# A graph-attention layer: a new front, with x times W ahead of the first attention and W products cut in halves

## The chip, the cores and the metric

The kernel runs on the 8 NeuronCores of one Trainium2 chip (two dies of four cores). The batch of 128 graphs is split evenly: each core takes 16 graphs of 64 nodes and works alone, with no traffic between cores. The metric is the device time of the slowest core, in microseconds. A core has five engines that run side by side, each through a list of instructions of its own in strict order: PE (TensorE, matrix products into PSUM), DVE (VectorE), ACT (ScalarE), POOL (GpSimd) and SP (SyncE, here only the issue of transfers). They meet by semaphores alone. The order of each list is written out by hand in the kernel.

## The reference

For each of 128 graphs, x is 64 nodes by 256 features, and adj one 64x64 matrix for all. The layer is:

```
Wh   = x @ W[h]                       # 4 heads, 256x256 each
e    = leaky(f1[n] + f2[m], 0.01)     # f1 = Wh @ a[h,:256], f2 = Wh @ a[h,256:]
attn = softmax(where(adj > 0, e, -1e9))
h    = elu(attn @ Wh)                 # heads side by side: 1024 columns
out  = elu(the same layer, one head, W_out 1024x256, a_out)
y    = relu(out @ w1 + b1) @ w2 + b2 + out
result = layernorm(x + (layernorm(y) * gamma + beta))
```

All is fp32. Products that must stay exact are made by three passes of a reduced fp32 type (fp32r): each operand is split into a high part and a low rest, and high x high, high x low and low x high are added in PSUM. Other products run in plain fp32, which the profile shows as two records of one product.

## The kernel before

**Tiling.** Two graphs of 64 nodes fill the 128 partitions of a tile; a core has 8 tiles. Two tiles are a chunk (256 rows), so there are chunks 0 to 3. The softmax of the first layer is worked in units (`UNITS`): tile 0, tile 1, then tiles 2-3, 4-5, 6-7. The second layer and the feed-forward part run in runs (`RUNS`): tiles 0-1, 2-3, 4-5, 6, 7.

**Stages for a chunk.** 1. `score_terms` (L958): f1 and f2 of all heads, from x transposed (`xT`) and the 8 columns W·a (`score_w`). 2. `spread_f2` (diagonal of f2, DVE or POOL), `score_spread` (L991, L992: mask plus f2 on all rows, into PSUM), `scores_1`, `shift_1`, `exp_1`, `softmax_1`: the attention matrix. 3. `att_transpose` (L1000), then its high and low parts by `pt_high` (ACT) and `pt_low` (DVE). 4. `attend` (L1018): Y = attn·x, with x split by `x_high` (ACT) and `x_low` (POOL). 5. `y_high`, `y_low`: the split of Y. 6. `head` (L927 to L929 with Y): Y·W[h], 12 products of 128x256 for each head. 7. `h_exps`, `h_ramp`, `h_high` (ACT), `h_finish` (DVE), `h_low` (POOL): the elu and the split of h. 8. `project` (L927 to L929 with Wo): h·W_out and the two columns W_out·a_out, 6 products for a head and tile. Then come the second attention, the feed-forward part and the two layernorms by runs.

So in this kernel the attention is applied to x first and W after it, in all four chunks.

**Weights.** `score_w` comes for heads 0 and 1 from DVE (`score_weights_v`, with a spread over all partitions by PE, L936) and for heads 2 and 3 from PE (`score_weights`, L946, on a transposed copy of W). W_out·a_out is made as rows (`wo_rows`, L968), copied by ACT and transposed into columns (`wo_columns`, L978).

**Loads.** All loads are issued by SP, in the order of its list: a, small vectors, W of head 0, the transposed W of heads 2 and 3 (512 KB), W of head 1, xT of chunk 0, adj, W_out transposed (1 MB), xT of chunk 1, x of chunk 0 (two halves of 64 partitions), xT of the other chunks, W of heads 2 and 3, W_out (1 MB), x of chunk 1, and the rest.

**What sets the order around the change.** Each engine waits at its list's head. On ACT, `x_high(1)`, which waits for the load of x of chunk 1, stands ahead of `pt_high(0)`, which chunk 0 needs. On PE, `attend(0, ...)` stands behind `wo_columns`.

## Time and profile before

| what | value |
|---|---|
| time, median of 3 runs (lowest to highest) | 135.78 us (134.98 to 136.2) |
| profiled execution: span of the slowest core, core 1 | 133.5 us (cores: 130.0 to 133.5) |
| PE / PEld / DVE / ACT / POOL busy | 82 / 69 / 71 / 55 / 48 % of the span |
| read from HBM, written | 8.83 MB, 1.05 MB |
| instructions | 1984 |

The page gives the profiled execution by its span, from the first instruction to the last; it lists no separate device time for it. The median of the runs lies 2.3 us above that span (135.78 - 133.5). Busy shares are means over stages that have different limits: the first 42 us are loads and short steps, then comes a stretch of dense products to about 113 us, and then a tail of short steps. PEclk is the clock granted to PE.

### The profile page before, as it was taken

Reading aid. Unit: us, or ns where it says so; the run is one execution under the profiler, and the core shown is the slowest. Engines: PE = TensorE matmul, PEld = TensorE weight load, DVE = VectorE, ACT = ScalarE, POOL = GpSimd, SP = SyncE. Lnnn points to the kernel's source line nnn. Section 1 sums busy time; section 2 is a strip of 40 time slices with the busy share of each in tenths; the row PEclk is TensorE's granted clock in tenths of the full one; section 3 lists DMA queues with packets and bytes.
Section 4 is the critical chain, followed back from the end, with each engine's and each line's share of the span. In section 5 each row is a group of like instructions: output and inputs, shape, how many; then the busy total and the mean of one; then the engine's idle time right before and its main releaser. Section 6 shows DMA issues by size and latency. Waiting matters only on the chain.

```text
span 133.5 us, 1984 instructions; the slowest of 8 cores (130.0 to 133.5 us)
## 1 busy us (share of the span) xinstructions
PE 108.8 (82%) x684; PEld 91.7 (69%) x684; DVE 95.4 (71%) x236; ACT 73.9 (55%) x140; POOL 64.5 (48%) x55
## 2 busy tenths in 40 slices
PE   3836559909697999998999999999997999999400
PEld 1146554402394999986999999999996899687300
DVE  5055206996678975999899943599983488989990
ACT  3021003150839899987988697876669924734000
POOL 2033003780796967999954211690252772224540
PEclk9999999995959999999999999999999999999985
DMA  0899999988997000000000000000020000020004
GB/s 8 168 266 285 123 237 312 221 172 206 218 214 192 32 0 0 5 2 0 0 0 5 0 0 0 0 5 0 0 81 0 0 5 2 0 79 0 0 0 157
DMA packets 5083, 10.00 MB, mean 75 GB/s; under 512 B 721, under 2 KB 3025, under 8 KB 4818
## 3 DMA queue, kind: packets, MB, share of 16 engines
q1 hardware_dynamic: 5074, 9.88, 30.7%
q8 instruction: 5, 0.08, 0.3%
q14 instruction: 4, 0.03, 0.1%
HBM read 8.83 MB, written 1.05 MB: 74 GB/s over the span
## 4 chain that ended last, share of the span: by engine, by line
PE 24%; DVE 19%; issue 16%; SPq 13%; DMA 10%; ACT 8%; POOL 6%; DVEq 0%; POOLq 0%; ACTq 0%
DMA place_x<-in_x_nodes 10%; SPq L193 6%; PE ps L927 5%; PE ps L928 4%; PE ps L929 4%; PE ps L1018 4%; POOL h_lo L267 3%; SPq L196 3%; DVE xr L809 2%; ACT x_hi L350 2%; DVE st L751 2%; DVE xr L796 2%; DVE diag L706 2%; DVE place_Wot L786 2%; POOL place_x L276 1%
## 5 line engine op out<-in xcount | busy, mean ns | idle before, releaser
L267 POOL TENSOR_TENSOR h_lo<-h_full,h_hi 128x512 fp32r<-128x512 f32 x16 | 20.4, 1289 | 16.5 <-ACT h_hi L350 16.5
L927 PE MATMUL ps<-Y_hi,W_hi 128*128 128x256 f32 x64 | 19.0, 297 | 1.0 <-DVE Y_lo L695 0.8
L927 PE MATMUL ps<-Wo_hi,h_hi 128*128 128x258 f32 x64 | 19.6, 306 | 0.0
L928 PE MATMUL ps<-Wo_lo,h_hi 128*128 128x258 f32 x64 | 18.1, 283 | 0.0
L929 PE MATMUL ps<-Wo_hi,h_lo 128*128 128x258 f32 x64 | 18.1, 282 | 0.0
L929 PE MATMUL ps<-Y_hi,W_lo 128*128 128x256 f32 x64 | 18.0, 282 | 0.0
L928 PE MATMUL ps<-Y_lo,W_hi 128*128 128x256 f32 x64 | 18.0, 281 | 0.0
L700 DVE SCALAR_TENSOR_TENSOR h_full<-h_full,ps 128x512 f32<-128x512 f32 x16 | 10.8, 685 | 9.4 <-ACT h_full L413 9.4
L247 POOL TENSOR_TENSOR x_lo<-place_x,x_hi 128x1024 fp32r<-128x1024 f32 x4 | 9.5, 2394 | 15.2 <-PE ps L992 10.6
L927 PEld LDWEIGHTS ps<-Y_hi,W_hi 128*128 128x128 f32 x64 | 12.1, 188 | 2.3 <-issue 1.9
L350 ACT ACTIVATE x_hi<-place_x 128x1024 fp32r<-128x1024 f32 x4 | 4.1, 1056 | 15.0 <-DMA place_x<-in_x_nodes 15.0
L927 PEld LDWEIGHTS ps<-Wo_hi,h_hi 128*128 128x128 f32 x64 | 12.1, 189 | 0.3
L928 PEld LDWEIGHTS ps<-Y_lo,W_hi 128*128 128x128 f32 x64 | 12.1, 188 | 0.3 <-issue 0.2
L928 PEld LDWEIGHTS ps<-Wo_lo,h_hi 128*128 128x128 f32 x64 | 12.2, 190 | 0.1
L929 PEld LDWEIGHTS ps<-Wo_hi,h_lo 128*128 128x128 f32 x64 | 12.1, 189 | 0.0
L929 PEld LDWEIGHTS ps<-Y_hi,W_lo 128*128 128x128 f32 x64 | 12.1, 188 | 0.0
L413 ACT ACTIVATE h_full<-h_full,ones 128x512 f32<-128x512 f32 x16 | 11.4, 722 | 0.4
L408 ACT ACTIVATE h_full<-ps 128x512 f32<-128x512 f32 x16 | 9.4, 596 | 3.8 <-PE ps L929 3.4
L350 ACT ACTIVATE Y_hi<-ps 128x1024 fp32r<-128x1024 f32 (+1 forms) x10 | 8.4, 854 | 3.8 <-PE ps L1018 2.5
L350 ACT ACTIVATE h_hi<-h_full 128x512 fp32r<-128x512 f32 x16 | 9.8, 624 | 0.8 <-DVE h_full L700 0.7
L292 POOL TENSOR_TENSOR rs<-ve,half 128x2 f32<-128x2 f32 (+1 forms) x5 | 3.6, 719 | 13.1 <-DVE ve L761 13.1
L958 PEld LDWEIGHTS ps<-score_w,place_xT 128*128 128x128 f32 x32 | 5.5, 259 | 6.2 <-DMA place_xT<-in_x_cols 3.1
(110 smaller groups left out, 282.1 us busy)
## 6 DMA issues: line engine op xcount, KB each, us to landing
place_x<-in_x_nodes SPq DMA_DIRECT2D x8, 256.0 KB, 13.5
place_W<-in_W SPq DMA_DIRECT2D x4, 256.0 KB, 12.5
place_Wot<-in_W_out_t SPq DMA_DIRECT2D x1, 1024.0 KB, 10.6
place_Wo<-in_W_out SPq DMA_DIRECT2D x1, 1024.0 KB, 20.4
xr<-in_x_rows SPq DMA_DIRECT2D x1, 1024.0 KB, 13.5
out<-xr SPq DMA_DIRECT2D x3, 256.0 KB, 2.5
place_Wt<-in_W_t SPq DMA_DIRECT2D x1, 512.0 KB, 6.3
place_xT<-in_x_cols SPq DMA_DIRECT2D x2, 256.0 KB, 10.9
```

The source lines that it names most:

```text
L193: sp.dma_start(x_sb[d * N:(d + 1) * N, c * G:(c + 1) * G], x_nodes[:, c * G:(c + 1) * G]).then_inc(s_x[c], 16)
L247: g_.tensor_sub(x_lo[:, c % 2], x_sb[:, c * G:(c + 1) * G], x_hi[:, c % 2].bitcast(F32)).then_inc(xsplit_lo, 1)
L267: g_.tensor_sub(h_lo[:, h], h_full[:, h], h_hi[:, h].bitcast(F32)).then_inc(h_lo_s, 1)
L350: return s_.activation(dst, src, ACT.Copy)
L408: s_.activation(h_full[:, h], ps[:, h], ACT.Exp).then_inc(h_exp, 1)
L413: s_.activation(h_full[:, h], h_full[:, h], ACT.Relu, bias=ones[:, 0:1], scale=-1.0).then_inc(h_min, 1)
L700: v_.scalar_tensor_tensor(h_full[:, h], h_full[:, h], -1.0, ps[:, h], ALU.mult, ALU.max).then_inc(h_elu, 1)
L927: mm(place, a_hi, b_hi, start=first and i == 0, stop=False)
L928: mm(place, a_hi, b_lo, start=False, stop=False)
L929: ins = mm(place, a_lo, b_hi, start=False, stop=last and i == n - 1)
L958: ins = mm(ps[:, TERM_BANKS[c], k:k + HD * 2], xT[:, c, ft, t * P:(t + 1) * P], score_w[:, ft], start=ft == 0, stop=ft == FT - 1)
L1018: ins = mm(place, xs[:, c % 2, 2 * t + b, ft * P:(ft + 1) * P], att1T[:, (c * T + t) % (2 * T), :, n], start=i == 0, stop=i == 1)
```

## The change

Chunk 0 changes its order of operations: x·W[h] is made first (`first_product`, 12 products of 128x256 for a head, from a split of xT), copied to SBUF (`xw_copy`), and the attention applied after it in plain fp32 (`first_attend`, 16 products of 128x128). Chunk 0 needs then neither x by nodes nor its split, nor a split of its attention, nor of Y; its attention matrices are held as blocks in a zeroed tile (`att0T`). Chunks 1 to 3 keep their order.

- `score_w`: DVE makes three heads (rows of a are picked and spread by PE from a split of a), PE the last one.
- W_out·a_out: 16 direct products (`wo_column`) in place of rows, copies and transposes.
- Softmax of units 0 and 1: f1 is added by PE, ACT scales by 0.01, DVE takes the maximum of both, and ACT subtracts the row's maximum as the bias of four exponentials.
- `head` becomes `head_high(c, h, ft)` and `head_low`, `project` becomes `project_high` and `project_low`: the same products, but those with a high part may run before the low part is there. They are placed singly in PE's list.
- Loads: adj, the small vectors and W of head 0 are one transfer; each x of a chunk is one transfer (and x of chunk 0 is not loaded by nodes); half as much transposed W; rows are laid out so that a partition's part is contiguous. The order is new; a comes by ACT's queue.
- The lists of all engines are written anew; in the tail the `keep_warm` products are gone.

```diff
-            a_spread()
-            score_weights()
-            score_terms(0)
...
+            score_weights_last()
+            warm_early(1)
+            warm_scores(1)
+            first_product(0)
+            first_product(1)
             score_terms(0)
             score_terms(1)
             score_spread(0)
             score_spread(1)
...
+            first_product(2)
+            score_spread(2)
             score_terms(2)
-            score_spread(2)
+            score_terms(3)
             att_transpose(0)
-            wo_rows(1, 0)
+            first_product(3)
+            first_attend(0, 1)
+            wo_column(0)
             att_transpose(1)
...
+            first_attend(0, 0)
+            first_attend(0, 2)
+            wo_column(1)
+            first_attend(1, 0)
+            first_attend(1, 1)
+            first_attend(0, 3)
+            wo_column(2)
+            first_attend(1, 2)
+            first_attend(1, 3)
+            wo_column(3)
+            att_transpose(2)
+            wo_column(4)
+            wo_column(5)
             score_spread(3)
+            wo_column(6)
+            wo_column(7)
             attend(1, 0, 0)
+            attend(1, 1, 0)
+            project_high(0, 0, 0)
+            project_high(0, 1, 0)
...
+            def first_product(h):
+                pe.wait_ge(wsplit_lo, h + 1)
+                pe.wait_ge(xt0_lo_s, 1)
+                if h < HD - 1:
+                    pe.wait_ge(scorew_out, h + 1)
+                else:
+                    pe.wait_ge(xw_out, 1)
+                for t in range(T):
+                    place = ps[:, XW_BANKS[h], t * O:(t + 1) * O]
+                    for ft in range(FT):
+                        n = slice(t * P, (t + 1) * P)
+                        mm(place, xT0_hi[:, ft, n], W_hi[:, h, ft], start=ft == 0, stop=False)
+                        mm(place, xT0_hi[:, ft, n], W_lo[:, h, ft], start=False, stop=False)
+                        ins = mm(place, xT0_lo[:, ft, n], W_hi[:, h, ft], start=False, stop=ft == FT - 1)
+                ins.then_inc(xw_done, 1)
+            def first_attend(t, h):
+                pe.wait_ge(xw_out, HD if h == 0 else h + 1)
+                pe.wait_ge(*pt_read(t))
...
+                for ot in range(OT):
+                    k = ot * ROWS + t * P
+                    ins = mm(ps[:, h, k:k + P], xw[:, t, h, ot * P:(ot + 1) * P], att0T[:, t, h], start=True, stop=True)
+            def wo_column(k):
+                if k == 0:
+                    pe.wait_ge(s_wot, 16)
...
+                for ot in range(OT):
+                    ins = mm(ps[:, BOOT, WO_COLS + 2 * k:WO_COLS + 2 * k + 2], Wot_sb[:, ot, k * P:(k + 1) * P], ao_sb[:, ot],
```

**ACT, ahead of chunk 0's attention.** Here `att1T` and `att0T` are the copies of the transposed attention, `place_x` x by nodes, `h_full` first x·W and then h. Before:

```order
L350 ACTIVATE x_hi<-place_x 128x1024 [waits load_x0]
L350 ACTIVATE W_hi<-place_W 128x2x256 [waits load_w2]
L350 ACTIVATE W_hi<-place_W 128x2x256 [waits load_w3]
L380 ACTIVATE place_Wt<-place_Wt 128x256 [waits shifted_v]
L350 ACTIVATE wo_row<-ps 2x512 [waits worow_done]
L350 ACTIVATE x_hi<-place_x 128x1024 [waits load_x1]
L350 ACTIVATE att1T<-ps 64x2x128 [waits pt_done]
```

Of the change:

```order
L396 ACTIVATE h_full<-ps 128x512 [waits xw_done]
L396 ACTIVATE Wo_hi<-place_Wo 128x2x256
L396 ACTIVATE att0T<-ps 64x2x64 [waits pt_done,zero]
L396 ACTIVATE h_full<-ps 128x512 [waits xw_done]
L396 ACTIVATE x_hi<-place_x 128x1024 [waits load_x1]
L435 ACTIVATE e_all<-e_all 128x512 [waits shifted_v]
L396 ACTIVATE x_hi<-place_x 128x1024 [waits load_x2]
L476 ACTIVATE h_full<-ps 128x512 [waits h_done] x2
```

The copy of chunk 0's attention has moved ahead of every split of x by nodes; the splits for chunks 1 and 2 stand between it and the first exponentials of the elu.

**PE, from the attention of chunk 0 to its first product with it.** Before:

```order
L1000 MATMUL ps<-ident,place_Wt 128x128 [waits scaled]
L968 MATMUL ps<-place_Wot,small_sb 2x512
L958 MATMUL ps<-score_w,place_xT 128x8 [waits load_xt_rest]
L978 MATMUL ps<-ident,wo_row 128x2 [waits f_out,worow_out]
L1018 MATMUL ps<-att1T,x_hi 128x4x64 [waits worow_out,f_out,xsplit_lo,pt_lo]
```

Of the change:

```order
L1072 MATMUL ps<-ident,e_all 128x128 [waits scaled]
L1087 MATMUL ps<-W_hi,xT_hi 128x256 [waits xw_out,xt0_lo,wsplit_lo]
...
L1102 MATMUL ps<-att0T,h_full 128x128 [waits zero,pt_first0,xw_out]
L1102 MATMUL ps<-att0T,h_full 128x128
L1041 MATMUL ps<-place_W,place_Wot 128x2 [waits f_out,load_w0,load_wot]
L1041 MATMUL ps<-place_W,place_Wot 128x2
L1072 MATMUL ps<-ident,e_all 128x128 [waits scaled]
L1072 MATMUL ps<-ident,e_all 128x128
L1102 MATMUL ps<-att0T,h_full 128x128 [waits zero,pt_first0,xw_out]
```

Products with W now stand ahead of the attention, and the first product that waits for the load of W_out transposed (`load_wot`) stands ahead of the second tile's transposes (L1072).

**SP, the loads in the middle of the list.** Before:

```order
L205 DMA place_Wot<-in_W_out_t 128x2048
L206 DMA place_xT<-in_x_cols 128x512
L193 DMA place_x<-in_x_nodes 64x1024 x2
L208 DMA place_xT<-in_x_cols 128x1024
L196 DMA place_W<-in_W 128x2x256 x2
L211 DMA place_Wo<-in_W_out 128x8x256
L193 DMA place_x<-in_x_nodes 64x1024 x2
```

Of the change:

```order
L230 DMA place_W<-in_W 128x512
L247 DMA place_Wo<-in_W_out 128x2048
L238 DMA place_x<-in_x_nodes 128x1024
L235 DMA place_xT<-in_x_cols 128x512 x2
L251 DMA place_Wot<-in_W_out_t 128x2048
L238 DMA place_x<-in_x_nodes 128x1024 x2
```

W of all heads and W_out now come ahead of x by nodes, and W_out transposed behind them.

## Rows read from the trace of the kernel before

**Rows 1.** The page's part 2: the span in 40 slices of 3.34 us.
```profile
PE   3836559909697999998999999999997999999400
PEclk9999999995959999999999999999999999999985
```

**Rows 2.** Stretches in us: busy time of each engine (instructions), granted clock, DMA share, GB/s.
```profile
0.00:10.00 10.00, 5.04 (x11) 2.49 (x11) 3.40 (x17) 2.17 (x3) 1.97 (x7) 1.00 0.60 147
10.00:20.00 10.00, 5.82 (x27) 5.64 (x28) 2.82 (x14) 0.37 (x1) 1.27 (x1) 1.00 0.94 216
20.00:30.00 10.00, 6.78 (x22) 2.89 (x22) 8.75 (x17) 3.43 (x6) 6.07 (x4) 1.00 1.00 235
```

**Rows 3.** The chain that ended last, in time: start us, us, what.
```profile
19.42 13.77 DMA place_x<-in_x_nodes
33.21 1.06 ACT x_hi L350
...
37.18 2.87 PE ps L1018 x12
...
42.55 0.36 PE ps L927
```

**Rows 4.** PE in time: start, us, line, out<-in [idle before <-releaser].
```profile
37.70 0.41 PE L1018 MATMUL ps<-att1T,x_hi 128*128 128x256 f32 x1
37.91 0.41 PE L1018 MATMUL ps<-att1T,x_lo 128*128 128x256 f32 x1
...
57.76 0.39 PE L927 MATMUL ps<-Y_hi,W_hi 128*128 128x256 f32 x1 [0.21 <-DVE Y_lo L689]
57.98 0.28 PE L928 MATMUL ps<-Y_lo,W_hi 128*128 128x256 f32 x1
58.10 0.28 PE L929 MATMUL ps<-Y_hi,W_lo 128*128 128x256 f32 x1
...
112.56 0.28 PE L929 MATMUL ps<-Wo_hi,h_lo 128*128 128x258 f32 x1
```

**Rows 5.** PE in time again: plain fp32 products and transposes.
```profile
18.30 1.87 PE L958 MATMUL ps<-score_w,place_xT 128*128 128x8 f32 x8 [3.02 <-DMA place_xT<-in_x_cols]
...
20.19 1.06 PE L992 MATMUL ps<-diag,block_ones 128*128 128x256 f32 x2
...
24.47 1.06 PE L958 MATMUL ps<-score_w,place_xT 128*128 128x8 f32 x8
...
25.99 1.02 PE L992 MATMUL ps<-diag,block_ones 128*128 128x512 f32 x2
30.06 0.69 PE L1000 MATMUL ps<-ident,place_Wt 128*128 128x128 f32 x2 [3.05 <-DVE place_Wt L679]
...
45.67 0.66 PE L1000 MATMUL ps<-ident,place_Wt 128*128 128x128 f32 x4
...
119.13 1.05 PE L1097 MATMUL ps<-place_xT,w_sb 128*128 128x128 f32 x8
```

**Rows 6.** ACT in time: a split of W, then the elu of chunk 0.
```profile
9.74 0.63 ACT L350 ACTIVATE W_hi<-place_W 128x512 fp32r<-128x512 f32 x1 [1.81 <-DMA place_W<-in_W]
...
44.24 0.60 ACT L408 ACTIVATE h_full<-ps 128x512 f32<-128x512 f32 x1 [0.48 <-PE ps L929]
44.87 0.72 ACT L413 ACTIVATE h_full<-h_full,ones 128x512 f32<-128x512 f32 x1
...
46.93 0.61 ACT L350 ACTIVATE h_hi<-h_full 128x512 fp32r<-128x512 f32 x1
47.45 1.19 ACT L350 ACTIVATE att1T<-ps 64x512 fp32r<-64x512 f32 x2
```

**Rows 7.** DVE in time beside POOL.
```profile
22.42 2.30 DVE L663 SCALAR_TENSOR_TENSOR ml<-mx 128x4 f32<-128x4 f32 x1
27.03 0.15 DVE L663 SCALAR_TENSOR_TENSOR ml<-mx 128x4 f32<-128x4 f32 x1
22.34 2.36 POOL L247 TENSOR_TENSOR x_lo<-place_x,x_hi 128x1024 fp32r<-128x1024 f32 x1 [10.63 <-PE ps L992]
```

More of the change, by code:

```diff
@@ L162, in count_of, with shifts_of, split_count, steps_1 @@
             return sems[u in on_pool], sum((v in on_pool) == (u in on_pool) for v in range(u + 1))
+        def shifts_of(u):
+            return shifted[u in POOL_SHIFTS], sum((v in POOL_SHIFTS) == (u in POOL_SHIFTS) and v not in ACT_SHIFTS for v in range(u + 1))
+        def split_count(c):
+            return c
+        def steps_1(u, n):
+            return sum(2 if v in F1_ON_PE else 3 for v in range(u)) + n - (u in F1_ON_PE)
+        def pt_read(u):
+            return (pt_first[u], 4) if u < T else (pt_lo, 2 * (u - T + 1))
         def run_tiles(j):
@@ L921, in _ @@
             mm = nc.tensor.matmul
-            def three(place, pairs, first=True, last=True):
-                n = len(pairs)
-                for i, ((a_hi, a_lo), (b_hi, b_lo)) in enumerate(pairs):
-                    mm(place, a_hi, b_hi, start=first and i == 0, stop=False)
-                    mm(place, a_hi, b_lo, start=False, stop=False)
-                    ins = mm(place, a_lo, b_hi, start=False, stop=last and i == n - 1)
-                return ins
-            def a_spread():
-                pe.wait_ge(s_arow, 16)
-                for h in range(VH):
-                    mm(ps[:, h], block_ones[0:1, 0:1].broadcast_to([1, P]), a_row_sb[:, h].rearrange("p w o -> p (w o)"), start=True, stop=True).then_inc(arow_done, 1)
@@ L1037, in project, with project_low @@
                 elif h == 0:
-                    pe.wait_ge(wosplit_lo, HD)
-                    pe.wait_ge(pt_lo, 2 * (UNIT_BANKS.index(4 + t) + 1))
+                    pe.wait_ge(wocols_lo, 1)
+                    pe.wait_ge(*pt_read(UNIT_BANKS.index(4 + t)))
+                if c == 0:
+                    pe.wait_ge(wosplit_lo, h + 1)
+                pe.wait_ge(h_hi_s, HD * c + h + 1)
+                place = ps[:, 4 + t, 0:WC]
+                for i, n in enumerate(project_rows(t)):
+                    mm(place, h_hi[:, h, n], Wo_hi[:, h * OT + i], start=h == 0 and i == 0, stop=False)
+                    mm(place, h_hi[:, h, n], Wo_lo[:, h * OT + i], start=False, stop=False)
+            def project_low(c, t, h):
                 pe.wait_ge(h_lo_s, HD * c + h + 1)
-                n = [slice(i * ROWS + t * P, i * ROWS + (t + 1) * P) for i in range(OT)]
-                ins = three(ps[:, 4 + t, 0:WC], [((h_hi[:, h, n[i]], h_lo[:, h, n[i]]), (Wo_hi[:, h * OT + i], Wo_lo[:, h * OT + i]))
-                                                 for i in range(OT)], first=h == 0, last=h == HD - 1)
+                for i, n in enumerate(project_rows(t)):
+                    ins = mm(ps[:, 4 + t, 0:WC], h_lo[:, h, n], Wo_hi[:, h * OT + i], start=False, stop=h == HD - 1 and i == OT - 1)
                 if h == HD - 1:
@@ L1115, in ffn_out, with warm_early, warm_scores, warm_y @@
                 ins.then_inc(ff_done, 1)
+            def warm_early(n):
+                pe.wait_ge(s_const_v, 2)
+                for i in range(n):
+                    mm(ps[:, 5, 0:P], block_ones, block_ones, start=True, stop=True)
+            def warm_scores(n):
+                pe.wait_ge(s_const_v, 2)
+                for i in range(n):
+                    mm(ps[:, 3, 0:P], block_ones, block_ones, start=True, stop=True)
+            def warm_y(n):
+                pe.wait_ge(*pt_read(1))
+                for i in range(n):
+                    mm(ps[:, 4, 0:P], block_ones, block_ones, start=True, stop=True)
             def keep_warm(n):
@@ L1212, in _ @@
[L1212 to L1214 removed]
+            project_low(2, 0, 2)
+            project_high(2, 1, 0)
+            project_low(2, 0, 1)
+            head_high(3, 1, 0)
+            project_high(2, 0, 1)
+            head_high(3, 0, 0)
+            head_high(3, 1, 1)
+            head_high(3, 0, 1)
+            project_high(2, 0, 3)
+            project_low(2, 1, 0)
+            att2_transpose(1)
+            project_high(2, 0, 2)
+            project_low(2, 1, 2)
@@ L1284 @@
         per_core.append(dict(
-            in_x_nodes=laid(own.transpose(1, 0, 2)),
-            in_x_cols=laid(rows.reshape(tiles // T, T * P, FT, P).transpose(3, 0, 2, 1)),
+            in_x_nodes=laid(_np.concatenate([own.reshape(tiles // T, -1, N, F).transpose(0, 2, 1, 3)[1:]] * 2, axis=1)),
+            in_x_cols=laid(rows.reshape(tiles // T, T * P, FT, P).transpose(0, 3, 2, 1)),
             in_x_rows=laid(rows.transpose(1, 0, 2)),
```

841 lines of the change are left out of this document (466 added, 375 removed).

## The prediction, as written before the result

> **What bounds the kernel now.** I read the slices of the page first. PE is busy in few tenths of a slice at the start and in 9 or more of nearly every slice from the fourteenth on; the granted clock falls in the tenth and the twelfth slice and stays full after that until the tail [rows 1]. So there are three stages: a front to about 42 us, a dense stretch, and a tail after about 113 us. The chain of waits tells what ends the front: the load of x of chunk 1 lands at 33.2 us, ACT then splits it (1.06 us), and only behind that come chunk 0's attention copies and its products, until the first product with W starts at 42.55 us [rows 3]. The copies of chunk 0 wait for a load that chunk 0 does not need, since ACT's list is strict. In the dense stretch one product of 128x256 follows another after 0.12 us [rows 4], which is PE's own pace. There, time comes only from fewer products or an earlier start.
>
> The yardstick is the first W product of chunk 1 at 57.76 us; the last dense product is at 112.56 us [rows 4], and from the yardstick to the end of the span lie 133.5 - 57.76 = 75.7 us. The change does not alter what must be done after the yardstick. So I work out when the changed kernel reaches it. The sum is made against the profiled span of 133.5 us; the median of the runs lies 2.3 us above it, and I add that at the end.
>
> **Part 1: from the loads to the second tile's transposes.** Call the moment at which PE can start them A. Three things can set it.
>
> (a) PE's own list. Its first step with data is the score weights of the last head, which needs 0.82 MB of loads. At the 147 GB/s of the first stretch [rows 2] that is 5.6 us. Before, W of head 1 needed 1.06 MB (7.2 us by the same rate) and landed at 9.74 [rows 6], 2.5 us later; with that lag the step starts at 8.1. Then, from the rows: 4 fp32 products on a slow PE 1.9 (the row at 18.30, [rows 5]); 24 products for two heads of x·W, half of them at the slow 0.21 and half at 0.12 [rows 4], 3.9; 8 fp32 products of the score terms at the warm price, 2 x 1.06 [rows 5]; two spreads, each now with one more fp32 product of 256 columns, as long as one of 512 (1.02 [rows 5]) plus 0.2 for the mask, 2.4; third head 1.4; third spread 1.2; other terms 2.1; two transposes 0.3 (four took 0.66, [rows 5]); fourth head 1.4; a first pair of attention products 0.5 (four fp32 products of 128 columns took 1.05 [rows 5]); one column pair 0.5. Sum 17.7, and 0.1 for each of some ten waits: A = 26.8.
>
> (b) The softmax. Before, 8.8 us passed from the end of the first spread (20.19 + 1.06) to the first transpose at 30.06 [rows 5]. The new one has fewer steps on DVE; I keep the 8.8 as its upper end. The first spread ends at about 17.2 in list (a), so the transposes come by 26.0 at the latest instead of 23.1, and A is 29.7 at most.
>
> (c) The load of W_out transposed, which the first column product waits for. With it 5.02 MB are in; before it was 2.4. By the rates [rows 2] 3.63 MB are in at 20 us and the rest at 25.9. Before, x of chunk 1 (5.82 MB, 29.3 us by the rates) landed at 33.2 [rows 3], 3.9 late. With that lag it lands at 29.8, and A is 30.3. This is an upper end: transfers of 1 KB and 256 B pieces are gone.
>
> I take **A = 28.5**, the middle of 26.8 and 30.3, since (b) and (c) are upper ends. For the lower end I allow 26.
>
> One rule weighs on (b). The same instruction on a 128x4 tile took 2.30 us while POOL worked and 0.15 at another time [rows 7]. I count five steps of this kind in the new softmax of units 0 to 2 (the diagonals and the scalings) and let half of them be hit once by a POOL step of 1.3 us: 3.2 us, which lies inside the 8.8. The Trainium skill, "SBUF — State Buffer", section "Who interferes with whom", says that a VectorE instruction with two SBUF inputs and a GpSimd instruction that reads SBUF exclude each other for the whole instruction. Taken in full, with every one of the five hit, it is 6.5 us, 3.3 more, and the time would be 127.8. The 2.30 row agrees that this happens; how often is not shown.
>
> **Part 2: from A to the yardstick.** PE has left: two transposes 0.3; fourteen attention products of 128 columns 3.7; fourteen column products, 0.265 each, 3.7; four transposes 0.7; one spread 1.2; chunk 1's sixteen attention products 1.9; chunk 0's 48 products with W_out, 5.8. That is 17.3. Beside it ACT has the elu of chunk 0: 0.60 + 0.72 + 0.61 for a head and 1.19 for the next attention [rows 6], 8.9 for all, and about 2 for the split of Y. It starts about 2.4 after A, so Y of the first half is split at about A + 12.5; PE is never short of products for long, and this step costs nothing as long as ACT is not held by the loads of x for chunks 1 and 2, which stand in its list ahead of the elu. I add 0.7 for the first wait: 18.0. The yardstick falls at 28.5 + 18.0 = 46.5 instead of 57.76, a gain of **11.3 us**. Where it comes from: chunk 0's 48 W products (5.8) are made while the loads run, its splits of x, attention and Y are gone, and x of chunk 1 is out of its way. What is late next is the load of W_out transposed.
>
> **Part 3: after the yardstick.** The number of products is the same. The halves of the W products let PE go on where it waited for a low part. The slices show 9 tenths or more [rows 1], so in the 54.8 us at most 5.5 were idle; I take half, 2.7, as what the new order may win or lose, and nothing for the likeliest. The tail has the same steps in nearly the same order; I put nothing for it. The warming products left out there are a few tenths of PE time at a place where DVE sets the pace.
>
> **Sum.** Span 133.5 - 11.3 = 122.2; with 2.3, **124.5 us**.
>
> **The rivals.**
>
> 1. *The wait for W_out transposed takes the place of the wait for x, and the clock falls in it.* For it: PE stands in strict order behind the first column product, from about 25.3 to 29.8; before, PE was idle 3.05 us ahead of 30.06 [rows 5], the granted clock read 5 tenths in the slice that follows [rows 1], which is the level of 1.2 GHz, and the attention products took 0.21 instead of 0.12 [rows 4]. Against it: larger pieces may land sooner. A is 30.3, and 6.8 us (two slices) at half pace lose about 3: 124.5 + 1.8 + 3 = 129.3.
>
> 2. *The front is ready earlier and the new order fills the gaps.* For it: all three limits of A but (a) are upper ends. A = 26, and 2.7 won after the yardstick: 124.5 - 2.5 - 2.7 = 119.3.
>
> 3. *PE is held below full clock through the whole dense stretch, and it is slower.* From A to the last dense product PE has 18.0 + 54.8 = 72.8 us. To be slower by over 1% (137.1) needs 12.6 us more, so a mean granted clock under 72.8 / 85.4 = 0.85. For it: the change puts more products, sooner, on all eight cores at once. Against it: before, the slices of the dense stretch read 9 tenths or more throughout [rows 1], with PE just as dense. At a mean of 0.8 it would be 124.5 + 18.2 = 142.7. The Trainium skill, "TensorE: Matmul & The Clock Gate", Part 1, tells of a current limiter that takes a die to 13/16 of the clock under dense products on three or more of its cores; by it the time would be 141.3. The rows here speak against it.
>
> 4. *The earlier front does not reach the end*: another engine sets the dense stretch, and 10 of the 11.3 us come back as waits. ACT needs about 11 us for a chunk's elu and splits, by [rows 6], PE 18 (54.8 / 3), so I see no such engine. About 135.
>
> **The numbers.** Forecast 0.52, rival 1 0.22, rival 2 0.20, rival 3 0.03, rival 4 0.03. The range reaches to both ends of A and of the order's part, and takes in rivals 1 and 2: 119 to 129.5. About 1% is what a measurement of this kernel can tell from no change. Faster by over 1% hold the forecast and rivals 1 and 2, 0.94; no change rival 4, 0.03; slower rival 3, 0.03.
>
> **What would show it.** Right: the first transposes of the second tile at 26 to 30 us, the first W product of chunk 1 at 44 to 49 us, and 73 to 78 us from there to the end. Rival 1: a wait of PE for the load of W_out transposed, and half clock in the slice behind it. Rival 3: a granted clock below full between 50 and 100 us. Wrong in another way: ACT waiting for x of chunk 2 ahead of the elu while PE is idle, or a stretch after the yardstick that is more than 3 us longer or shorter than 75.7.

## The result, and the profile after

The changed kernel takes 116.97 us (median of 4 runs, 116.27 to 118.07) where the kernel before takes 135.38 (median of 4, 134.76 to 136.2): a ratio of 0.861, 95% interval 0.854 to 0.867. The prediction said 124.5 with a range of 119 to 129.5. The sign was right; the gain, 18.4 us, is larger than the range allowed. Some executions of any of these kernels are slowed by a lower granted clock on one die or on single cores; the ratios leave them out, the medians of times do not.

In the profiled execution (118.07 us, span 116.3) core 3 is the slowest: its granted clock was 0.50 from 10.2 to 13.6 us, and it is 1.6 to 2.5 us behind the other seven. So stages are read from core 0 (span 114.7) and only the page is core 3's. The page, as [rows 1] of before; the last row counts packets by size:

```profile
span 116.3 us, 2106 instructions; the slowest of 8 cores (113.8 to 116.3 us)
PE   5969999998999999999999999999999999885300
PEclk9997699999999999999999999999999999999985
GB/s 99 205 247 364 287 364 311 342 355 200 0 0 6 0 3 0 0 6 0 0 0 0 0 6 0 0 6 0 92 1 0 0 0 6 6 0 0 90 0 180
DMA packets 3195, 9.23 MB, mean 79 GB/s; under 512 B 360, under 2 KB 624, under 8 KB 2800
PE 68%; DVE 15%; DMA 6%; issue 4%; ACT 4%; SPq 1%; POOL 1%; DVEq 0%
```

PE reads 9 tenths from the fourth slice on (one slice reads 8), where in [rows 1] that began at the fourteenth, and the loads (GB/s) are over after ten slices (29 us). The last line divides the chain that ended last by engine: 68% of the span is TensorE itself. The first three rows below are the three stretches of [rows 2] (last number: GB/s; the one ahead of it but one: granted clock), core 0:

```profile
0.00:10.00 10.00, 8.38 (x45) 8.08 (x46) 5.56 (x30) 3.81 (x6) 3.01 (x10) 1.00 0.78 208
10.00:20.00 10.00, 9.93 (x76) 9.15 (x75) 6.82 (x23) 5.97 (x17) 6.63 (x7) 1.00 0.96 323
20.00:30.00 10.00, 9.54 (x81) 9.16 (x82) 8.11 (x18) 9.09 (x18) 6.30 (x5) 1.00 0.81 276
37.00:92.50 55.50, 55.22 (x417) 52.74 (x418) 42.64 (x87) 41.68 (x82) 32.66 (x24) 1.00 0.02 6
92.68:114.70 22.02, 11.90 (x63) 9.13 (x62) 17.17 (x69) 5.68 (x17) 6.48 (x9) 0.89 0.10 37
```

208, 323 and 276 GB/s stand against 147, 216 and 235 in [rows 2], which is another core; over all cores it is 192 to 220, 313 to 327 and 264 to 288 against 109 to 176, 216 to 267 and 210 to 263. The fourth row is the dense stretch: PE is busy 55.2 of 55.5 us at a granted clock of 1.00. The fifth is the tail, with VectorE (third engine) busy 17.2 of 22.0. The marks of the prediction, from the time line of PE on core 0 (start, duration, line, count, idle time ahead of it with its cause):

```profile
7.97 1.05 PE L1017 MATMUL ps<-place_W,W_last_t_sb 128*128 128x2 f32 x8 [0.22 <-DMA W_last_t_sb<-in_W_last_t]
8.88 0.47 PE L1237 MATMUL ps<-block_ones 128*128 128x128 f32 x2
9.33 0.36 PE L1087 MATMUL ps<-W_hi,xT_hi 128*128 128x256 f32 x1
12.28 1.84 PE L1031 MATMUL ps<-score_w,place_xT 128*128 128x8 f32 x16
13.98 0.27 PE L1059 MATMUL ps<-mask_b,ident_b 128*128 128x256 bf16 x1
17.58 1.02 PE L1064 MATMUL ps<-diag,block_ones 128*128 128x512 f32 x2
18.44 1.85 PE L1031 MATMUL ps<-score_w,place_xT 128*128 128x8 f32 x16
20.14 0.42 PE L1072 MATMUL ps<-ident,e_all 128*128 128x128 f32 x2
22.47 0.51 PE L1041 MATMUL ps<-place_W,place_Wot 128*128 128x2 f32 x4
22.83 0.42 PE L1072 MATMUL ps<-ident,e_all 128*128 128x128 f32 x2
92.68 0.73 PE L1160 MATMUL ps<-Wo_hi,h_lo 128*128 128x258 f32 x4
```

The score weights of the last head start at 7.97, the second tile's transposes (A of the prediction) at 22.83, and the last four dense products at 92.68 (the fourth at about 93.0). On the other cores except core 3, A lies between 21.6 and 22.7. From the first column product (22.47 here) to the 92.68 row it is 70.1 to 70.2 us on all eight cores, core 3 too. So on these cores what moves the front moves the end by the same amount, and the experiments below are read by that: where the column product starts, and how long the stretch behind it is.

### The profile page after: what moved, and what is told of

Its sections match the earlier page's. It is cut to its first block, busy times and chain, and to the rows that moved or that the text cites. A ratio compares the mean times of both kernels' runs of the same rounds, so it can differ in the third digit from the quotient of the medians.

```text
span 116.3 us, 2106 instructions; the slowest of 8 cores (113.8 to 116.3 us)
## 1 busy us (share of the span) xinstructions
PE 103.4 (89%) x734; PEld 96.2 (83%) x734; DVE 86.0 (74%) x230; ACT 72.2 (62%) x148; POOL 61.4 (53%) x56
## 2 busy tenths in 40 slices
DMA packets 3195, 9.23 MB, mean 79 GB/s; under 512 B 360, under 2 KB 624, under 8 KB 2800
## 4 chain that ended last, share of the span: by engine, by line
PE 68%; DVE 15%; DMA 6%; issue 4%; ACT 4%; SPq 1%; POOL 1%; DVEq 0%
PE ps L1160 6%; PE ps L1154 6%; PE ps L1155 6%; DMA W_last_t_sb<-in_W_last_t 6%; PE ps L1116 5%; PE ps L1127 4%; PE ps L1128 4%; PE ps L1135 4%; PE ps L1102 4%; PE ps L1229 3%; PE ps L1213 3%; PE ps L1064 3%; PE ps L1031 3%; DVE xr L888 3%; PE ps L1041 3%
## 5 line engine op out<-in xcount | busy, mean ns | idle before, releaser
L1127 PE MATMUL ps<-Y_hi,W_hi 128*128 128x256 f32 x48 | 12.6, 290 | 0.0
L1160 PE MATMUL ps<-Wo_hi,h_lo 128*128 128x258 f32 x64 | 12.5, 297 | 0.0
L1128 PE MATMUL ps<-Y_hi,W_lo 128*128 128x256 f32 x48 | 12.2, 282 | 0.0
L322 POOL TENSOR_TENSOR place_x<-place_x,rows_sb 128x512 f32<-128x512 f32 (+1 forms) x5 | 5.6, 1113 | 12.5 <-DVE place_x L819 7.4
L1127 PEld LDWEIGHTS ps<-Y_hi,W_hi 128*128 128x128 f32 x48 | 9.1, 189 | 0.3 <-issue 0.2
L1213 PE MATMUL ps<-place_xT,w_sb 128*128 128x256 f32 (+1 forms) x40 | 8.0, 342 | 0.8 <-ACT place_xT L396 0.8
L1229 PE MATMUL ps<-w_sb,place_W 128*128 128x256 f32 x32 | 7.9, 385 | 0.2 <-ACT place_W L532 0.2
L281 POOL TENSOR_TENSOR W_lo<-place_W,W_hi 128x512 fp32r<-128x512 f32 x4 | 4.3, 1093 | 6.8 <-ACT W_hi L396 6.8
L1135 PE MATMUL ps<-Y_lo,W_hi 128*128 128x256 f32 x48 | 7.8, 287 | 0.0
L1213 PEld LDWEIGHTS ps<-place_xT,w_sb 128*128 128x128 f32 x40 | 6.3, 190 | 1.8 <-ACT place_xT L396 1.3
## 6 DMA issues: line engine op xcount, KB each, us to landing
place_x<-in_x_nodes SPq DMA_DIRECT2D x3, 512.0 KB, 15.3
```

The lines of the kernel that those rows point to most:

```text
L1127: mm(place, W_hi[:, h, ft, o], Y_hi[:, ft, h], start=ft == 0 and ot == 0, stop=False)
L1128: mm(place, W_lo[:, h, ft, o], Y_hi[:, ft, h], start=False, stop=False)
L1135: ins = mm(place, W_hi[:, h, ft, o], Y_lo[:, ft, h], start=False, stop=ot == OT - 1 and ft == FT - 1)
L1160: ins = mm(ps[:, 4 + t, 0:WC], h_lo[:, h, n], Wo_hi[:, h * OT + i], start=False, stop=h == HD - 1 and i == OT - 1)
L1213: ins = mm(ps[:, RUN_BANKS[j], ft * n:(ft + 1) * n], w1_sb[:, ot, ft * P:(ft + 1) * P], oT[:, r, ot], start=ot == 0, stop=ot == OT - 1)
L1229: ins = mm(ps[:, RUN_BANKS[j], i * O:(i + 1) * O], h1[:, t, ft], w2_sb[:, ft], start=ft == 0 and not SUM_ON_PE[j], stop=ft == FT - 1)
```

## The experiments

All times are medians; "after" is 116.97. **Theory:** the front is TensorE's own list, run without a wait from 8 us on, and each of its 15 us goes to the end one to one; it can be so since the loads come sooner than they did. **Rivals:** the gain is the load of x taken out of ScalarE's list (the prediction's headline); the loads would have been hidden anyway; the halves of the products or the warming products make it.

### Was the load of x the price of the old front?

In the kernel before:

```
 ACT:  exp_1(1); pt_high(0); pt_high(1); ...; first_y_high(1, 1);
+      x_high(1)          # stood ahead of pt_high(0)
 POOL: spread_late_f2(3); spread_late_f2(4); less_max(2);
+      x_low(1)           # stood ahead of spread_late_f2(3)
```

> The kernel before, with one thing changed: the split of x of chunk 1 (on ScalarE and on GpSimd) stands behind the copies of chunk 0 instead of ahead of them. Theory: in the kernel before TensorE is done with the second tile's transposes only at 33.2 us, and ScalarE is freed by the load at 34.3, so taking the load out of the way is worth 1 to 2 us and no more: 133.5 to 134.5 us. The gain of the change then comes from the rest. Rival (what the prediction named as what ended the front): the wait for x of chunk 1 is the front's price, and 3 us or more go: under 132.5 us.

Measured: 139.4 us, slower by 3.2% (ratio 1.032, interval 1.020 to 1.043). Both theories missed the sign, and the chain of waits of the slowest core, core 2, says why (start, duration):

```profile
32.27 1.79 PE ps L968 x2
34.07 1.81 PE ps L958 x8
35.88 0.94 PE ps L978 x8
42.34 2.40 POOL x_lo L247
44.74 5.91 POOL Wo_lo L240 x4
50.64 1.23 POOL h_lo L267
```

The load is gone from the front of this chain, and PE's own slow fp32 steps fill the place to 36.8 us: chunk 0's attention starts at 36.81 instead of 37.18. These are two cores of two executions (the 37.18 of [rows 3] is on core 1), and cores differ by more than that: the attention starts at 33.5 to 37.1 us on the eight cores before and at 31.8 to 37.7 here, with a median of 34.5 in both. The kernel before has a direct measure, TensorE's own wait ahead of the last step in front of the attention. On its slowest core (`wo_row` is the copy that stands on ScalarE behind the split of x):

```profile
36.41 0.77 PE L978 MATMUL ps<-ident,wo_row 2*128 2x2 f32 x8 [1.19 <-ACT wo_row L350]
```

So the 13.77 us of the chain in [rows 3] made TensorE wait for 1.2 us there; on two more cores this wait is 1.5 and 2.1 us, and on five there is none. Then, in this run, x's split, moved back on GpSimd, pushes the low parts of W_out and h behind it, and TensorE waits 1.9 us for those until 52.01 (1.9 on all eight cores). The edit brought this cost in, so the time of this run does not weigh the load alone. The chain names who came last, not by how much.

### What the early arrival of W_out transposed is worth

In the changed kernel, on SP's queue:

```
 load_xt(3)
-sp.dma_start(Wot_sb, W_out_t)
 load_x(2); load_x(3); ...; sp.dma_start(rows3_sb, rows3)
+sp.dma_start(Wot_sb, W_out_t)
```

> The changed kernel with the load of W_out transposed issued last of all, behind the feed-forward weights, the rows and x. It then lands at about 29 us instead of 20.7. Theory: TensorE's list is strict, so it waits at the first column product, which it reaches at about 22 us, for some 7 us, and the whole kernel moves by that: 123 to 125 us. Rival 1 of the prediction adds half clock behind the wait: 126 to 128 us. Rival: the work behind has slack to take the wait up: under 120 us.

Measured: 127.0 us, 10.0 more, as rival 1 had it. PE's wait, and the windows behind it (columns as above), on core 6:

```profile
30.65 1.01 PE L1041 MATMUL ps<-place_W,place_Wot 128*128 128x2 f32 x4 [8.60 <-DMA place_Wot<-in_W_out_t]
```

```profile
26.00:32.00 6.00, 1.35 (x7) 1.35 (x8) 0.00 (x0) 0.00 (x0) 2.73 (x2) 0.52 0.30 116
32.00:38.00 6.00, 6.00 (x36) 6.00 (x36) 3.01 (x8) 2.10 (x4) 0.00 (x0) 0.63 0.00 0
38.00:44.00 6.00, 5.92 (x48) 5.49 (x49) 3.78 (x7) 5.67 (x12) 2.89 (x3) 1.00 0.01 3
```

This is rival 1 of the prediction, made on purpose. The column product starts at 28.7 to 30.8 us on the eight cores instead of 21.3 to 24.3, and the granted clock is 0.52 and 0.63 in the two windows behind the start of the wait, so for the most part at the level of 1.2 GHz; from there to the last dense products it is 72.3 to 73.4 us instead of 70.2, so half clock costs 2 to 3 us (the prediction had put 3). Nothing takes the wait up.

### Why the loads were not late

Three kernels undo properties of the loads' layout, a fourth two of these edits together. W in pieces of 1 KB (all of one load still in one stretch of device memory; x by columns, W_out and the last head's W likewise):

```
-sp.dma_start(W_raw[:, h], W[h - 1])                            # W[h] is [P, FT, O]
+sp.dma_start(W_raw[:, h], W[h - 1].rearrange("f p o -> p f o"))  # W[h] is [FT, P, O]
```

> The changed kernel with the loads of W (heads 1 to 3), of W of the last head transposed, of x by columns and of W_out in pieces of 1 KB instead of 2 to 8 KB; the bytes, the order of the loads and all other work are the same. Theory: the loads came sooner than predicted because the pieces are larger. W of heads 1 and 2 then lands 2 us later than the 8.5 to 9 us of the changed kernel, all loads end at 35 us or later instead of 29, and the time is 119 to 121 us. Rival: the rate does not hang on the pieces; the loads end at 28 to 30 us and the time stays at 116.5 to 117.5 us.

Pieces apart, as before (the pieces of W are then 1 KB too; those of x by columns stay at 2 KB):

```
-sp.dma_start(W_raw[:, h], W[h - 1])
+sp.dma_start(W_raw[:, h], W[:, :, h])        # W is [P, FT, HD, O]
-sp.dma_start(xT[:, c], x_cols[c])
+sp.dma_start(xT[:, c], x_cols[:, c])         # x_cols is [P, CHUNKS, FT, ROWS]
```

> The changed kernel with W of heads 1 to 3 and x by columns laid in device memory as in the kernel before: each load then takes pieces of 1 KB (W) or 2 KB (x) that lie 4 or 8 KB apart, where in the changed kernel all of one load lies in one stretch. Theory: of the 9 us by which the loads came sooner than predicted, the size of the pieces explains only part (1 KB pieces ended them 1.5 us later), and their being in one stretch the larger part; then W of heads 1 and 2 land 2 us or more later, all loads end after 32 us, and the time is 119 to 122 us. Rival: the layout does nothing, and the time stays at 116.5 to 117.6 us.

x in halves, as before (each half is read in pieces of 4 KB that lie 16 KB apart, so this undoes more than the halves):

```
-sp.dma_start(x_sb[:, c * G:(c + 1) * G], x_nodes[c - 1])
+for d in range(2):
+    sp.dma_start(x_sb[d * N:(d + 1) * N, c * G:(c + 1) * G], x_nodes[:, c * G:(c + 1) * G])
```

> The changed kernel with x of chunks 1 to 3 loaded as in the kernel before, in two loads of 64 partitions each, both from the same rows; bytes are the same. Theory: loads of 64 partitions run at a lower rate, all loads end at 31 to 34 us instead of 29, and since x of chunk 1 stands ahead of W_out transposed, that one lands 2 to 3 us later, TensorE waits for it at the first column product, and the time is 118 to 120.5 us. Rival: halves cost nothing and the time stays at 116.5 to 117.6 us.

And the last two together:

> The changed kernel with both undone: W and x by columns in pieces that lie apart, and x of chunks 1 to 3 in two loads of 64 partitions from the same rows. Theory: the prediction's limit (c) was right for loads laid as before, and it is the new layout that took it away; W_out transposed lands at 26 to 30 us on the slowest core, TensorE waits for it or for x by columns, half clock follows, and the time is 124 to 129 us (the prediction's rival 1 said 129.3). Rival: the two overlap, and it is no worse than the worse of them alone: 120 to 123 us.

Measured: 119.9 us (1 KB pieces; ratio 0.879, interval 0.864 to 0.894), 122.5 (apart; 119.8 to 124.4), 120.8 (halves; ratio 0.884, 0.878 to 0.890), 123.3 (apart and halves: ratio 0.902, interval 0.890 to 0.913). The first column product starts at 22.0 to 24.2, 22.3 to 29.8, 22.2 to 24.1 and 21.8 to 26.9 us on the eight cores. By the theories all loads were to end at 35 us or later (1 KB), after 32 (apart) and at 31 to 34 (halves). They end at about 29 to 30, 28 to 33 and 29 to 31 us on the eight cores, so the times came out nearer to the forecasts than the reasons did. The slowest core waits for a load in each, and these are the rows of PE: pieces of 1 KB on core 3, apart on core 4, halves on core 5:

```profile
24.08 0.61 PE L1041 MATMUL ps<-place_W,place_Wot 128*128 128x2 f32 x4 [1.13 <-DMA place_Wot<-in_W_out_t]
```

```profile
21.44 1.06 PE L1031 MATMUL ps<-score_w,place_xT 128*128 128x8 f32 x8 [1.74 <-DMA place_xT<-in_x_cols]
```

```profile
24.06 0.61 PE L1042 MATMUL ps<-place_W,place_Wot 128*128 128x2 f32 x4 [1.57 <-DMA place_Wot<-in_W_out_t]
```

A wait of 1.6 us can be dear: on that core with halves the clock fell behind it, and from the column product to the last dense products it takes 73.0 us instead of 70.2. Its windows:

```profile
20.00:24.00 4.00, 2.49 (x20) 2.16 (x19) 3.34 (x8) 3.75 (x9) 0.45 (x1) 1.00 0.98 227
24.00:28.00 4.00, 3.94 (x21) 3.94 (x22) 2.54 (x7) 1.09 (x2) 4.00 (x4) 0.57 1.03 274
```

SP's queue is held as well. Its rows on core 4, in the changed kernel, with pieces apart, and (the first step only) with 1 KB pieces:

```profile
5.26 1.19 SPq L235 DMA_DIRECT2D place_xT<-in_x_cols  x2
6.50 0.43 SPq L251 DMA_DIRECT2D place_Wot<-in_W_out_t  x1
```

```profile
7.83 3.96 SPq L235 DMA_DIRECT2D place_xT<-in_x_cols  x2
11.82 1.28 SPq L251 DMA_DIRECT2D place_Wot<-in_W_out_t  x1
```

```profile
7.59 2.51 SPq L235 DMA_DIRECT2D place_xT<-in_x_cols  x2
```

On this core W_out transposed takes 14.4 us from issue to landing in the changed kernel and 15.3 with pieces apart, so it lands at 20.9 and at 27.1: 5.3 of the 6.2 us pass ahead of its issue. Core 4 is the extreme case. With pieces apart the two issues of x take 2.7 to 4.8 us on three cores and 1.1 to 1.5 on five, where the changed kernel has 1.0 to 1.5; with 1 KB pieces in one stretch they take 1.9 to 2.9 on all eight. So the distance between pieces is not shown to be the cause, and their number alone does not order the runs either (3579 packets apart, 5115 with 1 KB pieces, 3195 in the changed kernel). What holds the queue is not settled.

What follows: each edit costs. Whether the costs add up is open. The rival's word, no worse than the worse alone, fits the medians (122.5 and 120.8, together 123.3), but the four runs with pieces apart reach from 119.8 to 124.4, and the lowest runs are nearer to a sum: 3.6 and 3.2 us above the lowest of the changed kernel, together 5.6. The landing of W_out transposed, median of the eight cores, looks like a sum too: 21.1 us in the changed kernel, 23.3 apart, 22.6 in halves, 25.2 with both. The theory's 124 to 129 us was too long. With both it lands at 21.6 to 25.8 us. The prediction's rates gave 25.9 for loads laid as before, without any lag; the 3.9 us of lag that it added were wrong, and the new layout brings the landing forward by another 4.

### What warm products at the start are worth

```
-warm_early(1); warm_early(1); warm_scores(1); ...   # ten products in all; the expectation says twelve
 a_spread()
 score_weights_last()
 first_product(0)
```

> The changed kernel without the twelve products that warm TensorE before and between its first steps. Theory: the prediction's sum for TensorE's list was too long because it priced the first steps at half clock; without the warm products the granted clock falls to half in the first 14 us or so, the 24 products of the first two heads take 0.21 instead of 0.12 us each (2.2 us more), the fp32 products about 1 us more, and the time is 118.5 to 120.5 us. Rival: the first 12 us are set by the loads and the splits, and the time stays at 116.5 to 117.5 us.

Measured: 118.7 us (ratio 0.878, interval 0.870 to 0.886): 1.7 more, as the theory said. On three cores nothing changes (column product at 21.6 to 22.0), on the other five it starts at 22.8 to 24.8; core 2 is the worst, 24.83:

```profile
7.34 1.87 PE L1017 MATMUL ps<-place_W,W_last_t_sb 128*128 128x2 f32 x8 [0.94 <-DMA W_last_t_sb<-in_W_last_t]
9.07 0.56 PE L1087 MATMUL ps<-W_hi,xT_hi 128*128 128x256 f32 x1
9.64 0.41 PE L1089 MATMUL ps<-W_hi,xT_lo 128*128 128x256 f32 x1
14.33 2.15 PE L1031 MATMUL ps<-score_w,place_xT 128*128 128x8 f32 x16
```

```profile
9.00:14.30 5.30, 5.30 (x25) 5.30 (x26) 1.82 (x12) 1.81 (x4) 3.67 (x4) 1.00 0.99 300
```

Score weights and 24 products take 1.73 and 5.26 us at the slow pace of 0.21, against 0.91 and 2.95 in the changed kernel; the prediction had 1.9 and 3.9 (half of them slow). It summed the front as if the warming products were not there. The theory's "granted clock falls to half" is wrong in its word: the window's row reads 1.00 while the pace is half.

### What the dense stretch holds

Extra products, then the halves joined, then the tail's warming products put back:

```
+for _ in range(4 if ft == 0 and ot == 0 else 0):
+    mm(place, W_hi[:, h, ft, o], Y_hi[:, ft, h], start=True, stop=True)
```

> The changed kernel with 48 more products of 128x256 in the dense stretch: the first W product of each head of chunks 1 to 3 is made four more times into the same place, which the real one then clears. Theory: TensorE's pace sets the stretch, so each costs 0.12 us, 5.7 us in all; but VectorE, which has a backlog of the layer norms when the last dense product is done, catches up meanwhile, so the tail gives back up to 1 us: 121.5 to 122.8 us. Rival: part of the dense stretch waits for another engine and the extra products fall into its waits: under 120.5 us.

```
-head_high(2, 0, 0) ... head_high(2, 0, 1) ... head_low(2, 0)   # apart, others between
+head_high(2, 0, 0); head_high(2, 0, 1); head_low(2, 0)          # at head_low's place; W_out alike
```

> The changed kernel with the halves joined again: all six or twelve products of a head (W or W_out) stand together on TensorE, at the place where the last half stood; nothing else is moved. Theory: from the first tiles on, TensorE was 3.0 us quicker to the last dense product than predicted, of which about 1.7 us are fp32 steps that were priced too high and about 1.3 us the halves, which fill the waits for low parts; joined, TensorE waits 1.3 to 4 us more, 118 to 121 us. Rival: the halves are worth nothing, 116.5 to 117.5 us.

```
 att2_transpose(4)
+keep_warm(1)
 attend_2(4)
+keep_warm(2)
 out_transpose(4)
```

> The changed kernel with the three warming products of the kernel before put back into the tail (one ahead of the last attention of layer 2, two ahead of the last transposes). Theory: the tail is set by VectorE, 17.3 of its 22 us busy, and the time does not move by more than 0.4 us: 116.5 to 117.4 us. Rival: the tail grew by 1.0 us since TensorE falls to half clock without them: 116 us or less.

Measured: 121.9 us with 48 more products (ratio 0.899, interval 0.891 to 0.907); 123.3 joined (0.907, 0.897 to 0.916); with the warming products a ratio of 0.864, 0.854 to 0.874, no change from the 0.861 of the changed kernel (its median is 118.8; its four runs reach from 117.0 to 131.8).

The 48 products lengthen the stretch on all cores from 70.2 to 75.3 us, 5.1 of the 5.7 that they cost at 0.12 each: TensorE is the bound there, and some 0.6 us fell into waits. The tail kept its 22 us (118.7 - 96.5 on core 0; in the changed kernel 114.7 - 92.7), so the second half of that expectation, VectorE catching up, is wrong. Joined, the stretch takes 75.3 us on core 0, and PE stands idle 4.2 us in it for VectorE and ScalarE, where it was 0.2 in the changed kernel; the two groups of PE with the longest waits on core 0 from 22.5 us to the end of the stretch (busy, mean | idle time ahead of them):

```profile
L1116 PE MATMUL ps<-att1T,x_hi 128*128 128x256 f32 x24 | 7.0, 324 | 1.7 <-DVE h_full L779 1.7
L1072 PE MATMUL ps<-ident,e_all 128*128 128x128 f32 x13 | 2.2, 284 | 0.9 <-DVE e_all L753 0.9
```

So the halves are worth up to 5.1 us in this order, where the theory had 1.3 to 4; up to, since the order of everything else was made for halves.

### A version that is faster than both, and one that is not

VectorE's tail loses one step to ScalarE:

```
 VectorE: stats_1(2); 
+         minus_mean(1)      # -mean * rs, 0.15 us
 ...
-         norm_2(1); norm_2(2)
 ScalarE: o_exps(4);
+         norm_act(1)        # Identity(rs * x + (-mean * rs)), per tile
```

> The changed kernel with the last step of the second layer norm (multiply and shift, 0.34 us a tile) of runs 1 and 2 moved from VectorE to ScalarE; VectorE keeps one small step for each (0.15 us). Theory: VectorE's list sets the tail, and it loses 1.4 us there and gains 0.3; the end comes 0.7 to 1.2 us sooner, 115.8 to 116.3 us. Rival: the chain through the last run's layer norms sets the end, and what VectorE is spared becomes idle time: 116.7 to 117.3 us.

Measured 115.92 us (ratio 0.854, interval 0.848 to 0.860). Run again beside the changed kernel:

> The changed kernel with the last step of the second layer norm of runs 1 and 2 on ScalarE, once more, in one batch with the changed kernel itself. Theory: 0.7 to 1.2 us under the changed kernel. Rival: the difference seen before was one of batches; the two lie within 0.4 us.

> The changed kernel itself, for the comparison with the version above: 116.3 to 117.7 us.

Measured 116.42 (0.857, 0.851 to 0.863) and 116.83 (0.863, 0.856 to 0.870). The medians are 0.4 us apart, between the theory and the rival, and the intervals overlap, but the spans of the single cores speak for the theory: their median is 113.5 and 113.6 us in the two batches with the step moved, and 114.5, 114.5 and 114.6 in the three of the changed kernel. The two steps on ScalarE, core 0 of the second batch:

```profile
101.50 1.09 ACT L542 ACTIVATE xr<-xr,nb,rs 128x256 f32<-128x256 f32 x2
108.11 1.09 ACT L542 ACTIVATE xr<-xr,nb,rs 128x256 f32<-128x256 f32 x2 [2.66 <-DVE nb L898]
```

ScalarE was idle there, and about 1 us of VectorE's backlog goes: VectorE's list does set the tail, as the theory said.

The other try starts the front's products earlier (W of head 1 ahead of the last head's W in SP's queue, x of chunk 0 on ScalarE's):

```
 TensorE: a_spread()
-         warm_scores(1); warm_early(1); score_weights_last(); warm_early(1); warm_scores(1); first_product(0)
+         first_product(0); score_weights_last(); warm_early(2)
 VectorE: +xt_low(); score_weights_v(0); mask(); -xt_low()
 XW_BANKS = (3, 0, 1, 2)   # was (0, 1, 2, 0)
```

> The changed kernel with the last step of the second layer norm of runs 1 and 2 on ScalarE as in the run with that alone, and a front in which TensorE makes the x times W products of head 0 right behind the rows of a: their result goes to a bank that nothing else uses then, the low part of x is the first thing VectorE does, W of head 1 is loaded ahead of W of the last head transposed, and x of chunk 0 is issued by ScalarE's queue. Theory: whatever the first transposes of the second tile gain, the end gains, since from there to the last dense product all cores take the same 70.2 us; TensorE saves the 1.4 us of head 0 behind 8 us but then waits for the low part of W of head 1, so A comes 0.5 to 1.2 us sooner and the time is 0.5 to 1.2 us under that of the run with the layer norm alone: 114.6 to 115.5 us. Rival: the loads set the front, A stays, and the time is 115.7 to 116.3 us.

> The changed kernel itself once more, beside the version above. It should stand at 116.3 to 117.5 us; the difference to the version above is 1.3 to 2.3 us by the theory and 0.7 to 1 us by the rival.

Measured: 123.26 us (119.3 to 124.5; ratio 0.884, interval 0.878 to 0.891), beside 117.68 for the changed kernel (0.863, 0.858 to 0.867). PE on core 7:

```profile
8.33 0.36 PE L1104 MATMUL ps<-W_hi,xT_hi 128*128 128x256 f32 x1 [1.83 <-DVE xT_lo L776]
8.96 0.41 PE L1105 MATMUL ps<-W_lo,xT_hi 128*128 128x256 f32 x1
```

```profile
6.00:8.30 2.30, 0.49 (x5) 0.29 (x4) 0.81 (x2) 1.15 (x2) 0.24 (x1) 1.00 1.01 269
8.30:15.40 7.10, 7.07 (x35) 7.10 (x36) 4.51 (x26) 1.70 (x4) 3.08 (x4) 0.53 0.96 295
```

x of chunk 0 was not there in time (ScalarE waited 2.0 us for it, until 6.83), PE stood idle for 1.83 us in which the warming products had been, and the dense products behind ran at a granted clock of 0.53 for some 7 us. All eight cores have a wait of 1.4 to 2.4 us there; the clock fell behind it on three (0.52, 0.53 and 0.77 in this window), and on the other five it read 1.00. The column product starts at 22.6 to 25.9 us. The theory was wrong, and so was the rival's time, though it named the loads: the front's products are not bound by their place in the list, and the products that look like waste were the cover of the wait.

## Why the prediction was wrong

Its steps against core 0 of the changed kernel (us):

| step | predicted | measured |
|---|---|---|
| first score weights | 8.1 | 7.97 |
| PE's list from there to A | 17.7 + 1.0 for waits | 14.9 |
| A pushed towards limits (b) and (c) | + 1.7 | 0 |
| A | 28.5 (26 to 30.3) | 22.8 |
| A to the last dense product | 72.8 | 70.2 |
| last dense product (about 93.0) to the end | 20.9 | 21.7 |
| from the span to the time | 2.3 | 1.8 |
| sum | 124.5 | 116.5 |

**What failed is part 1**, and 5.7 of the 8.0 us lie there.

(1) *The list, 3.8 too long.* Two terms are prices of a slow PE: score weights 1.9 against 0.91 (and 0.45 of warming products behind them, which the sum left out), and the products of the first two heads 3.9 against 2.95. In the changed list ten warming products stand ahead and between; without them the slowest core measures 1.73 and 5.26 for the two. Other terms are no prices of a slow PE but lengths of rows, where the next step starts before a row's end: the two pairs of score terms 2.1 each against 1.70 (a row is 1.84 or 1.85 long), and the two spreads 2.4 against 1.76. The spread of [rows 5] and that at 17.58 are both 1.02 long, and the step behind the latter starts after 0.86. The ten waits, 1.0, were none on core 0. So some 1.5 us are the slow prices (net of the warming products), 1.4 the lengths of rows, and 1.0 the waits; the other terms miss by 0.1 in all. The lower end that I allowed for A, 26, had the same errors in it, so the range could not hold the time.

(2) *The middle taken, 1.7.* Two upper ends were used as if one of them would bind. (c) was 29.8 against a landing at 20.4 to 22.1 us: 3.9 of lag that was not there even with loads laid as before, and some 4 that the new layout took; the prediction had said in words that the small pieces were gone from (c), and put no number on it. (b) was 8.8 from the end of the first spread to the first transposes against 5.0, of which PE waited for none.

On (b) and the rule that the prediction weighed, VectorE on core 0 shows both cases in one softmax, the second with GpSimd idle:

```profile
18.50 1.36 DVE L753 TENSOR_TENSOR e_all<-e_all,z 128x256 f32<-128x256 f32 x1
21.04 0.43 DVE L753 TENSOR_TENSOR e_all<-e_all,z 128x256 f32<-128x256 f32 x1
```

GpSimd worked from 18.40 to 19.58 on the low part of W_out, and the same instruction took 0.93 us longer. By the Trainium skill, "SBUF — State Buffer", section "Who interferes with whom", the two exclude each other. The rows agree, and since PE did not wait, it cost nothing here.

**Parts 2 and 3** were nearly right as a sum: from A to the last dense product 72.8 against 70.2. Of the 2.6, 1.2 are the column products (0.265 each, a row's length in [rows 5] again; a pair of four records takes 0.34 to 0.37, so 0.18 each, fourteen times), 0.6 the fp32 attention products (0.22 each instead of 0.265), 0.3 the spread and the transposes, and the rest fewer waits. The yardstick itself, the first W product of chunk 1, was a bad one: the new order puts it (38.70 on core 3, 36.9 on core 0) ahead of part of chunk 0's products, so the parts on its two sides can't be compared with 18.0 and 75.7. The last 0.8, in the tail, stays open (over the eight cores 20.9 to 22.1 before, 21.5 to 22.1 after): it is neither the warming products nor VectorE's backlog from the dense stretch. That part 3 put nothing for the order came out by its sum, not by its reason: joined, the halves would have cost up to 5.1 us more.

**"What ends the front is the load of x"** was read off the chain and is refuted as a price: TensorE's wait for it was 1.2 us on the slowest core and none on five of eight, since PE's own list ended nearly as late. The conclusion drawn from it (11.3 us come from starting earlier) held for another reason: of the first three 10 us PE was busy 3.8 to 6.1, 5.8 to 8.2 and 6.3 to 8.0 on the eight cores before, and 7.7 to 8.6, 9.7 to 10.0 and 9.5 to 9.8 after (warming products included).

**The rivals.** Rival 1 did not happen, but its mechanism is real: made on purpose, it cost 10 us, with the half clock that it named. Rival 2 (the front earlier, the order filling gaps) was the nearest: its first term, 2.5, came as 5.7; its second, 2.7, as 2.6 up to the last dense product, but 2.1 of these are fp32 prices and not filled gaps. Rival 3 is refuted: the granted clock is 1.00 from 37 to 91 us on all eight cores. By the Trainium skill, "TensorE: Matmul & The Clock Gate", Part 1, a current limiter holds dense products on three or more cores of a die at 13/16. The dense stretch of the changed kernel's trace does not show it; one untraced run (the changed kernel with the tail's warming products, 131.8 us) has a mean granted clock of 0.83 on the four cores of one die, and what that was is not known. Rival 4 is refuted by the 48 products: TensorE is the bound. **What is not shown** is how much of the 18.4 us the new order of chunk 0 itself holds: no run undoes it alone. The loads laid as before, the halves joined and the warming products left out each make the changed kernel longer, by 6.3, 6.3 and 1.7 us.

## What to carry to other kernels

A front is priced with the state of the engine that the new order gives it: look at what the changed list puts ahead of each step before taking a duration from a trace in which the engine was slow, and take the distance to the next start, not the length of a row. An upper end is a bound and no half of a mean; where two of three limits are bounds from above, the third is the forecast, and the range goes down from it too. The longest piece of the chain says who came last, not what its removal is worth: look for what ends just before it. A load that arrives 1.6 us late for a strict list can cost more than that (2.8 us more on one core here), when the engine comes back at half clock.

## What the runs showed that was not expected

- TensorE ran at half pace in two ways that the profile tells apart. On core 3 of the changed kernel the granted clock itself fell (0.50 from 10.2 to 13.6 us), and so it did behind late loads (0.52 and 0.57 in the windows above). Without the warming products, core 2 made 24 products at 0.21 us each with a granted clock of 1.00 in the same window; its first products, from 4 us on, had that pace already, and it had been idle for 0.94 us ahead of the score weights. The granted clock alone does not tell the pace.
- All eight cores of the changed kernel's profiled execution take the same 70.1 to 70.2 us from the first column product to the last dense products, whatever their front did. In other kernels it was longer where TensorE had waited for W_out transposed (71.6 and 73.0 us on two cores with halves, 72.3 to 73.4 on all with that load last).
- The issue of a load can be held: two issues of 256 KB took 1.0 to 1.5 us on SP's queue in the changed kernel, 1.9 to 2.9 on all cores with pieces of 1 KB, and up to 4.8 on three cores with pieces that lie 4 or 8 KB apart.
